# Three graph hops on one core: the last degrees of hop 1 summed ahead of the gathered rows, and the closing of the first phase shared out differently

## The chip, the core and the metric

One core of a Trainium2 chip runs the whole program. TensorE (PE) multiplies, VectorE (DVE) and ScalarE (ACT) work element by element, GpSimd (POOL) issues the indirect gathers, SyncE (SP) issues the plain loads and stores. The metric is the device time of one execution in microseconds; the time of a kernel is the median of its runs.

## What is computed

Two graph layers on 3125 nodes with 256 features, 50000 edges sorted by target. The first layer is one weighted aggregation; the second makes three hops with the degrees as norms.

```python
def _L0_gnn_ref(h, sym_norm, W, b, src, dst):
    hw = jnp.matmul(h, W)
    agg = jax.ops.segment_sum(hw[src] * sym_norm[:, None], dst, num_segments=n_nodes)
    return jax.nn.relu(agg + b)

def _L1_gnn_ref(x, W, b, src, dst):
    out_norm = jnp.clip(out_deg, 1.0, None) ** (-0.5)
    in_norm = jnp.clip(in_deg, 1.0, None) ** (-0.5)
    h = x
    for i in range(3):
        h = h * out_norm[:, None]
        h = jax.ops.segment_sum(h[src], dst, num_segments=N)
        h = h * in_norm[:, None]
        h = h @ W[i] + b[i]
        if i < 2:
            h = jax.nn.relu(h)
    return h

x = _layernorm(x + _L0_gnn_ref(x, edge_weight, L0_W, L0_b, src, dst))
x = _layernorm(x + _L1_gnn_ref(x, L1_W, L1_b, src, dst))
```

## The kernel before

The nodes make 25 tiles of 128 (`NT`). The edges are cut into 391 chunks of 128; eight chunks are a unit, two chunks are a block, so a unit has four blocks. Phase 0 (f = 0) is the first layer and goes over all 49 units. Each of the three hops (f = 1 to 3) has a dense part, for the first 1536 target nodes, as matmuls of hp with a matrix A that phase 0 built, and a sparse part of the last 15 units (`HOP_UNITS`). The last unit has seven chunks: its block 3 has one.

In the sparse part POOL gathers rows of hp_d (L594), 119 gathers in a hop, at most six blocks ahead of TensorE. TensorE multiplies them with one-hot matrices (`gather_block`, L1506) into psG (blocks 0 and 1) or psH (blocks 2 and 3); VectorE adds the two blocks of a pair into windows of acc (`hop_unit`, L1258). Hop 1 also sums the in-degrees: ahead of each pair TensorE multiplies the one-hots with ones (L1501), and VectorE adds the sums to the row indeg (L1262), which lies in the memory ring.

Tiles whose windows are complete leave the sparse part early (`TAILS`). TensorE multiplies acc by W (`lin`, L1432). VectorE scales and adds the bias (L1148), ScalarE makes an f32 value vv (L708) and its bf16 high part (L710), and three parts follow one another: the remainder on VectorE (`remainder`, L1106), the middle part on ScalarE (`middle`, L682), the low part on VectorE (`low_part`, L1111). SyncE then stores the tile's three parts into hp_d (L525). The next hop's first gather waits until all 25 tiles are stored. For the last tile of a hop the f32 value is made by VectorE (the helper v, L766).

Norms need degrees as columns. `turn` transposes a group of tiles of indeg by tiny f32 matmuls (L1561), `scale` clips and inverts them on VectorE (L1271, L1272), ScalarE takes the root (L742). The groups are in `DEGREES`; the last group, tiles 22 to 24, is turned behind the last unit, so hop 1 makes lin of tiles 22 to 24 there (`REST_1` = 22), where hops 2 and 3 make only tile 24 (`REST` = 24). POOL clears acc for the next hop in two steps, behind lin of tile 21 (L589) and behind the last lin (L591). In phase 0 ScalarE itself clears a tile of acc right after its middle part (L684).

Each engine runs its instructions in the order of the program; every wait is written out by hand. The order on TensorE in a unit is: block, share of the dense part, lin of the tiles that stand at this block, next block. A queue is held up by the first wait that is not met.

```python
lo, hi = TAILS.get(i, (0, 0))
return lo, min(hi, REST_1) if f == 1 else hi
...
pe.wait_ge(s["added"], HOP_UNITS * UB + UB)
if f == 1:
    pe.wait_ge(s["degs"], HOP_UNITS * UB + UB)
    turn(len(SCALED) - 1)
for t in range(REST_1 if f == 1 else REST, NT):
    lin(f, t, True).then_inc(s["lin"], 1)
```

Of the kernel before, what the change touches and what calls it, by code (L numbers as in the profile page):

```python
# [22 lines left out]
F32 = mybir.dt.float32  # L23
# [53 lines left out]
COUNTED = 3  # L77
REST_1 = 22
DEGREES = {6: (0, 12), 10: (12, 16), 11: (16, 19), 12: (19, 21), 13: (21, 22)}
DENSE_TILES = ND // P  # L80
assert DEGREES[6] == (0, DENSE_TILES)
SCALED = [*DEGREES.values(), (REST_1, NT)]
PADU = 2
# [26 lines left out]
def tails_in(f, i):  # L110

    lo, hi = TAILS.get(i, (0, 0))
    return lo, min(hi, REST_1) if f == 1 else hi

# [17 lines left out]
def gnn_program(nc, x, src_c, dst_c, wt_c, dst_r, w0, b0, w1, b1, out):  # L132
    ctx = ExitStack()
    with ctx:
# [37 lines left out]
        thr = sb("thr", [P, 2], F32)  # L172
        diag_rows = sb("diag_rows", [P, ND // P], F32)[0:ND // P, :]

# [122 lines left out]
        def share_degs(f, b):  # L297

            return share_bank(f, b // 2)[0:1, 2 * HALVES * W:2 * HALVES * W + 2 * W]

        s_turned = sem("s_turned")
        s_diag = sem("s_diag")
# [174 lines left out]
        def _(sp):  # L477
# [8 lines left out]
            for f in range(HOPS + 1):  # L486
# [3 lines left out]
                if f == 1:  # L490
                    sp.wait_ge(s_ind, 1)
                    sp.wait_ge(s["degs"], UB)
                    sp.dma_start(deg_rows, ring[0:1, 0:ND].rearrange("o (t d) -> o t d", d=P)).then_inc(s_turned, 16)

# [127 lines left out]
        def _(act):  # L622
# [55 lines left out]
            act.wait_ge(s_norm, 1)  # L678

            def middle(f, m):  # L680
                act.wait_ge(S[f]["rem"], m + 1)
                nc.scalar.copy(hp[:, m, 1, :], vv_of(f)[:, m % 4, :]).then_inc(S[f]["mid"], 1)  # L682
                if f == 0:
                    nc.scalar.copy(acc[:, :, m * P:(m + 1) * P],  # L684
                                   zcol[:, 0:1].unsqueeze(2).to_broadcast([P, HALVES, P])
                                   ).then_inc(S[1]["clear"], 1)

            def tail(f, steps):
# [4 lines left out]
                for t in steps:  # L693
# [4 lines left out]
                    a = t - 1  # L698
                    closing = 0 < f < HOPS and a == NT - 1
                    if closing:  # L700
                        middle(f, t - 2)
                    if not last and 0 <= a < NT:
# [4 lines left out]
                        if not closing:  # L707
# [3 lines left out]
                                             scale=scale).then_inc(s["vhi"], 1)  # L711
                    if not last and 0 <= t - 2 < NT and not closing:
                        middle(f, t - 2)

            tail(0, range(NT + 2))

            act.wait_ge(s_path, 1)
# [29 lines left out]
        def _(dve):  # L747
# [296 lines left out]
            def round_open(j):  # L1044
                with dve.If(j < 1):
                    dve.wait_ge(S[0]["added"], 1)
                    dve.wait_ge(s_adda, len(A_CLEARS))
                    dve.sem_inc(ROUND["added"], 1)
                    dve.sem_inc(ROUND["adda"], 1)
                dve.sem_inc(ROUND["open"], 1)  # L1050
# [62 lines left out]
            def tail(f, steps):  # L1113
# [5 lines left out]
                for step in steps:  # L1119
                    t = step  # L1120
                    closed = 0 < f < HOPS and t >= NT - 1
                    if closed and t == NT - 1:
                        remainder(f, t - 2)
                        low_part(f, t - 3)
                        remainder(f, t - 1)
# [40 lines left out]
                    if normed and t < NT:  # L1166
                        dve.wait_ge(s_dve, stats)
                        vec.bn_aggr(mv[:, k, :], bst[:, k, :]).then_inc(s["var"], 1)  # L1168
                    if not last and 0 <= step - 2 < NT and not closed:
                        remainder(f, step - 2)  # L1170
                    if not last and 0 <= step - 3 < NT and not closed:
                        low_part(f, step - 3)
                    if closed and step == NT:
                        low_part(f, NT - 3)
                        remainder(f, NT - 1)
                        low_part(f, NT - 2)
                        low_part(f, NT - 1)
# [70 lines left out]
            for f in range(1, HOPS + 1):  # L1248
                s = S[f]

                def hop_unit(r, u, q, between=None):
                    gst = starts(gtab, u * UB + UB, UB, NPAD)
                    for pair in (0, 2):
                        dve.wait_ge(r["done"], q * UB + UB + pair + 2)
                        for b in (pair, pair + 1):
                            dve.wait_ge(r["added"], q * UB + UB + b)
                            win = acc[:, :, bass.ds(gst[b], W)]
                            vec.tensor_tensor(win, win, share(f, b), ALU.add).then_inc(r["added"], 1)  # L1258
                            if f == 1:
# [60 lines left out]
                for i in range(HOP_UNITS):  # L1320

                    def between(pair):
                        split = UB - 2 if i == HOP_UNITS - 1 else UB - 1
                        tail_steps(tails_at(f, i, range(split, UB) if pair else range(split)))
                        if f == 1 and pair and i in DEGREES:
                            scale(SCALED.index(DEGREES[i]))

                    hop_unit(s, FIRST + i, i, between)
                    if i + 1 in EVACS:
                        dense_out(EVACS.index(i + 1), i + 1)  # L1330
                if f == 1:
                    scale(len(SCALED) - 1)
                tail_steps(range(REST_1 if f == 1 else REST, NT + 3))


        @block.tensor
        def _(pe):
# [146 lines left out]
            for f in range(1, HOPS + 1):  # L1484
                s = S[f]
                prev = S[f - 1]

                def gather_block(r, q, e, n, landed, u=0):

                    b = n % UB  # L1490
                    slots = slots_of(b, u)
                    pe.wait_ge(r["landed"][n % ROW_BLOCKS], landed)
                    if b % 2 == 0:
                        pe.wait_ge(r["hot"], e * 2 + b // 2 + 1)
                        pe.wait_ge(r["added"], q * UB + b + 2)
                        if f == 1:
                            pe.wait_ge(r["degs"], q * UB + b + 2)
                    if f == 1 and b % 2 == 0:
                        pair = hot_1[:, b * BC:(b + 2) * BC, :].rearrange("p (b c) w -> p b c w", c=BC)
                        for c in range(BC):  # L1500
                            mm(share_degs(f, b), ones_h[:, 0:1], pair[:, :, c, :], start=c == 0, stop=c == BC - 1)  # L1501
                    for h in range(HALVES):
# [61 lines left out]
                for i in range(HOP_UNITS):  # L1564
                    for b in range(UB):
# [4 lines left out]
                        for n in range(at, to):  # L1570
                            dense_tile(n)
                        at = to
                        for t in tails_at(f, i, (b,)):
                            if t == tails_in(f, i)[0]:
# [12 lines left out]
                pe.wait_ge(s["added"], HOP_UNITS * UB + UB)  # L1587
                if f == 1:
                    pe.wait_ge(s["degs"], HOP_UNITS * UB + UB)
                    turn(len(SCALED) - 1)  # L1590
                for t in range(REST_1 if f == 1 else REST, NT):
                    lin(f, t, True).then_inc(s["lin"], 1)
# [33 lines left out]
```

## Time and profile before

| | us |
|---|---|
| median of 3 runs | 1027.35 (1026.65 to 1027.55) |
| profiled execution | 1026.85 |
| its span | 1025.0 |
| PE busy | 914.2 (89%) |
| POOL busy | 746.4 (73%) |
| DVE busy | 627.0 (61%) |
| ACT busy | 228.4 (22%) |

Phase 0 lasts to about 530 us, the hops follow: hop 1 from 531, hop 2 from 700, hop 3 from 863. A share of busy time over the whole span says little here, since the phases have different limits. The page's chain shows what ended last; the timelines show the closings of the phases.

### The profile page before, as it was taken

Reading aid. Unit: us, or ns where it says so; the run is one execution under the profiler, and the core shown is the slowest. Engines: PE = TensorE matmul, PEld = TensorE weight load, DVE = VectorE, ACT = ScalarE, POOL = GpSimd, SP = SyncE. Lnnn points to the kernel's source line nnn. Section 1 sums busy time; section 2 is a strip of 40 time slices with the busy share of each in tenths; the row PEclk is TensorE's granted clock in tenths of the full one; section 3 lists DMA queues with packets and bytes.
Section 4 is the critical chain, followed back from the end, with each engine's and each line's share of the span. In section 5 each row is a group of like instructions: output and inputs, shape, how many; then the busy total and the mean of one; then the engine's idle time right before and its main releaser. Section 6 shows DMA issues by size and latency. Waiting matters only on the chain.

```text
span 1025.0 us, 18783 instructions
## 1 busy us (share of the span) xinstructions
PE 914.2 (89%) x6315; PEld 636.2 (62%) x6315; DVE 627.0 (61%) x2548; ACT 228.4 (22%) x516; POOL 746.4 (73%) x774
## 2 busy tenths in 40 slices
PE   4699999999999998978889999979999968999985
PEld 3699987777777777755644455654445654544653
DVE  8899887778888884688662224662122473222487
ACT  7422221123333320224330002341000252000011
POOL 7677777777777777777727777765777776777774
PEclk9999999999999999999799999989999999999999
DMA  5333333333333333467655555764555686555676
GB/s 160 94 101 102 103 99 97 98 99 103 103 102 105 99 103 105 145 185 220 197 178 158 159 157 166 203 187 145 158 159 156 189 241 195 158 158 160 195 231 190
DMA packets 68670, 152.84 MB, mean 149 GB/s; under 512 B 14896, under 2 KB 38694, under 8 KB 68568
## 3 DMA queue, kind: packets, MB, share of 16 engines
q0 software_dynamic: 41616, 121.49, 42.3%
q1 hardware_dynamic: 26952, 30.09, 8.9%
q8 instruction: 52, 0.85, 0.4%
q14 instruction: 50, 0.41, 0.1%
HBM read 130.29 MB, written 21.22 MB: 148 GB/s over the span
## 4 chain that ended last, share of the span: by engine, by line
PE 34%; POOL 32%; issue 12%; DVE 10%; DMA 10%; ACT 1%; DVEq 1%; ACTq 0%
POOL rows L559 20%; POOL rows L594 12%; PE psW L1532 8%; DMA rows<-hp_d,src 8%; PE psG L1351 5%; PE psW L1351 5%; PE psA L1432 5%; PE psA L1383 3%; PE psA L1532 3%; PE psH L1506 2%; PE psG L1506 2%; DMA rows<-x_in,src 1%; DVE bst L1161 1%; DMA hp_d<-hp 1%; DVE hp L1111 1%
## 5 line engine op out<-in xcount | busy, mean ns | idle before, releaser
L559 POOL DMA_INDIRECT rows<-x_in,src x391 | 389.3, 996 | 122.2 <-issue 114.2
L594 POOL DMA_INDIRECT rows<-hp_d,src x357 | 343.5, 962 | 135.9 <-issue 99.6
L1532 PE MATMUL psA<-A,hp 128*128 128x512 bf16 x900 | 208.5, 379 | 0.0
L1351 PEld LDWEIGHTS psW<-W,rows 128*128 128x128 f32 x780 | 165.8, 305 | 56.2 <-DMA rows<-x_in,src 28.8
L1351 PEld LDWEIGHTS psG<-W,rows 128*128 128x128 f32 x784 | 166.9, 305 | 51.7 <-DMA rows<-x_in,src 30.9
L1351 PE MATMUL psW<-W,rows 128*128 128x32 f32 (+1 forms) x780 | 164.9, 374 | 21.2 <-issue 8.2
L1351 PE MATMUL psG<-W,rows 128*128 128x32 f32 (+1 forms) x784 | 166.3, 374 | 15.7 <-DMA rows<-x_in,src 13.6
L638 ACT CAST hp<-psA 128x400 bf16<-128x400 f32 x200 | 92.5, 494 | 257.2 <-PE psA L1383 241.2
L1532 PEld LDWEIGHTS psA<-A,hp 128*128 128x128 bf16 x900 | 82.2, 98 | 86.5 <-issue 0.4
L1432 PE MATMUL psA<-W,acc 128*128 128x256 f32 x396 | 112.6, 413 | 11.2 <-DVE ring L1145 4.3
L1258 DVE TENSOR_TENSOR acc<-acc,psG 128x128 f32 x90 | 25.9, 288 | 155.6 <-PE psG L1506 144.8
L1383 PE MATMUL psA<-hp 128*128 128x400 bf16 x280 | 115.9, 517 | 0.0
L965 DVE TENSOR_SCALAR W<-iotw,edge_mem 128x32 f32<-128x32 f32 (+1 forms) x391 | 106.3, 326 | 4.0 <-issue 2.6
L1532 PE MATMUL psW<-A,hp 128*128 128x512 bf16 x450 | 105.5, 379 | 0.0
L993 DVE TENSOR_SCALAR hp<-iotm,edge_mem 128x400 bf16<-128x400 f16 x280 | 90.3, 322 | 0.0
L1432 PEld LDWEIGHTS psA<-W,acc 128*128 128x128 f32 x396 | 74.4, 202 | 23.5 <-issue 4.3
L1258 DVE TENSOR_TENSOR acc<-acc,psH 128x128 f32 x90 | 25.6, 285 | 103.1 <-PE psH L1506 99.0
L990 DVE TENSOR_SCALAR hp<-iotr,edge_mem 128x128 bf16<-128x128 bf16 x296 | 75.9, 258 | 0.0
L949 DVE TENSOR_TENSOR A<-A,hp 128x400 bf16 x200 | 71.5, 357 | 3.4 <-DVE A L949 2.2
L696 ACT ACTIVATE sd<-mv,epsc 128x1 f32<-128x1 f32 x50 | 14.7, 294 | 241.8 <-DVE mv L1168 241.8
L1532 PEld LDWEIGHTS psW<-A,hp 128*128 128x128 bf16 x450 | 40.7, 98 | 41.8
L1506 PEld LDWEIGHTS psG<-hot,rows 128*128 128x128 bf16 x1080 | 40.9, 99 | 36.7 <-DMA rows<-hp_d,src 24.9
(169 smaller groups left out, 851.0 us busy)
## 6 DMA issues: line engine op xcount, KB each, us to landing
hp_d<-hp SPq DMA_DIRECT2D x75, 192.0 KB, 3.0
rows<-x_in,src POOLq DMA_INDIRECT x391, 2.9
rows<-hp_d,src POOLq DMA_INDIRECT x357
x_d<-ring SPq DMA_DIRECT2D x25, 128.0 KB, 2.5
ring<-x_d SPq DMA_DIRECT2D x25, 128.0 KB, 3.8
ring<-x_in SPq DMA_DIRECT2D x24, 128.0 KB, 3.5
out<-ring SPq DMA_DIRECT2D x24, 128.0 KB, 3.8
W<-w_in SPq DMA_DIRECT2D x1, 768.0 KB, 5.2
```

What stands on the lines that cost most here:

```text
L559: pool.indirect_dma_start(row_slot(p, k), None, x, bass.IndirectOffsetOnAxis(ap=src[:, u * UC + k:u * UC + k + 1], axis=0)).then_inc(S[0][ ...
L594: pool.indirect_dma_start(rows[:, row_of(n, k), :], None, hp_d[(f - 1) % 2], bass.IndirectOffsetOnAxis(ap=column, axis=0)).then_inc(r["lan ...
L638: nc.scalar.copy(share_a[:, k, :], bank).then_inc(s_evac, 1)
L949: vec.tensor_tensor(win, win, share_a[:, k, :].rearrange("p (q d) -> p q d", d=WA), ALU.add).then_inc(s_adda, 1)
L965: return vec.tensor_scalar(hot_w[u % SETS][:, k, 0:width], iotw[:, 0:width], edge_tab[:, u, LOC, k:k + 1], edge_tab[:, u, WT, k:k + 1], AL ...
L990: last = vec.tensor_scalar(hot_r[p][:, k, :], iotr[:, :], edge_tab[:, u, SRCR, k:k + 1], None, ALU.is_equal)
L993: last = vec.tensor_scalar(hot_m[:, k, :], iotm[:, :], edge_tab[:, u, KEY, k:k + 1], None, ALU.is_equal)
L1351: last = mm(share(0, b)[:, h, 0:width], row_slot(p, k)[:, h * P:(h + 1) * P], hot_w[p][:, k, 0:width], start=k == slots[0], stop=k == slot ...
L1383: last = mm(joint_bank(b) if joint else build_banks(b)[k - slots[0]], hot_r[p][:, k, :], hot_m[:, k, :], start=first, stop=not joint or k ...
L1432: last = mm(lin_bank(f, t), lhs, rhs, start=h == 0, stop=last_step and h == HALVES - 1)
L1506: last = mm(share(f, b)[:, h, :], rows[:, row_of(n, k), at:at + P], hot_1[:, k, :], start=k == slots[0] and part == 0, stop=k == slots[-1] ...
L1532: last = mm(psD(g, h), hp[:, t, part, h * P:(h + 1) * P], A[:, t, g * GC:(g + 1) * GC], start=t == 0 and part == 0, stop=t == NT - 1 and p ...
```

## The change

In hop 1's last unit TensorE makes the degree sums of all four blocks at once, behind block 0 and ahead of the wait for block 1's rows, into a free part of psW[1]; VectorE adds them to indeg at the head of the unit. Behind block 1's matmuls TensorE turns tiles 22 to 24, and VectorE scales them between tiles 21 and 22. Lin of tiles 22 and 23 then stands inside the unit, as in the other hops, and only tile 24 is left behind it.

At the end of phase 0 VectorE makes the f32 value of tile 24, and the order of its remainders and low parts there is written out; ScalarE clears the tiles 23 and 24 of acc behind the middle part of tile 24. A further wait stands in a branch for inputs that need extra rounds. `REST_1` is renamed.

```diff
@@ ScalarE, middle and tail
-                if f == 0:
+                if f == 0 and m >= NT - 2:
+                    cleared.append(m)
+                elif f == 0:
                     nc.scalar.copy(acc[:, :, m * P:(m + 1) * P],
...
-                    closing = 0 < f < HOPS and a == NT - 1
-                    if closing:
+                    closing = f < HOPS and a == NT - 1
+                    if closing and f:
                         middle(f, t - 2)
...
-                    if not last and 0 <= t - 2 < NT and not closing:
+                    if not last and 0 <= t - 2 < NT and not (closing and f):
                         middle(f, t - 2)
             tail(0, range(NT + 2))
+            for m in cleared:
+                nc.scalar.copy(acc[:, :, m * P:(m + 1) * P], zcol[:, 0:1].unsqueeze(2).to_broadcast([P, HALVES, P])
+                               ).then_inc(S[1]["clear"], 1)
@@ VectorE, tail
                     if closed and step == NT:
+                        if f == 0:
+                            k = (NT - 1) % 4
+                            dve.wait_ge(s["nrm"], NT)
+                            v("ts", vv[:, k, :], xp[:, k, :], norm[:, 0, NT - 1:NT], None, ALU.mult)
+                            remainder(f, NT - 2)
                         low_part(f, NT - 3)
@@ VectorE, hop_unit
+                    ahead = f == 1 and isinstance(q, int) and q == HOP_UNITS - 1
+                    if ahead:
+                        dve.wait_ge(s_degp, 1)
+                        for b in range(UB):
+                            dve.wait_ge(r["degs"], q * UB + UB + b)
+                            win = indeg[:, bass.ds(gst[b], W)]
+                            vec.tensor_tensor(win, win, last_deg(b), ALU.add).then_inc(r["degs"], 1)
...
-                            if f == 1:
+                            if f == 1 and not ahead:
@@ VectorE, between
+                        if f == 1 and i == HOP_UNITS - 1 and not pair:
+                            tail_steps(tails_at(f, i, (0,)))
+                            scale(len(SCALED) - 1)
+                            tail_steps(tails_at(f, i, (1,)))
+                        else:
+                            tail_steps(tails_at(f, i, range(split, UB) if pair else range(split)))
...
-                if f == 1:
-                    scale(len(SCALED) - 1)
-                tail_steps(range(REST_1 if f == 1 else REST, NT + 3))
+                tail_steps(range(REST, NT + 3))
@@ TensorE, gather_block
+                    ahead = f == 1 and isinstance(q, int) and q == HOP_UNITS - 1
+                    if ahead and b == 1:
+                        pe.wait_ge(r["hot"], e * 2 + 2)
+                        pe.wait_ge(r["degs"], q * UB + UB)
+                        degree_pair(psW[1][0:1, 0:2 * W], 0)
+                        degree_pair(psW[1][0:1, 2 * W:4 * W], 2).then_inc(s_degp, 1)
                     pe.wait_ge(r["landed"][n % ROW_BLOCKS], landed)
...
@@ TensorE, the units of a hop
+                        if f == 1 and i == HOP_UNITS - 1 and b == 1:
+                            pe.wait_ge(s["degs"], HOP_UNITS * UB + UB)
+                            turn(len(SCALED) - 1)
                         for t in tails_at(f, i, (b,)):
...
-                if f == 1:
-                    pe.wait_ge(s["degs"], HOP_UNITS * UB + UB)
-                    turn(len(SCALED) - 1)
-                for t in range(REST_1 if f == 1 else REST, NT):
+                for t in range(REST, NT):
                     lin(f, t, True).then_inc(s["lin"], 1)
```

`degree_pair(to, b)` holds the two matmuls that stood in `gather_block` before, and `last_deg(b)` is the quarter of psW[1] for block b. `tails_in` gives hop 1 the same tiles as the others.

## Rows read from the trace of the kernel before

**Rows 1.** The page: the chain by engine, and POOL's hop gathers (busy, mean ns).

```profile
PE 34%; POOL 32%; issue 12%; DVE 10%; DMA 10%; ACT 1%; DVEq 1%; ACTq 0%
...
L594 POOL DMA_INDIRECT rows<-hp_d,src x357 | 343.5, 962 | 135.9 <-issue 99.6
```

**Rows 2.** Timeline, POOL, end of hop 1: start, us, engine, line, operation, [idle <-releaser].

```profile
681.15 0.95 POOL L594 DMA_INDIRECT rows<-hp_d,src  x1 [0.30 <-issue]
...
693.65 1.06 POOL L591 MEMSET acc<- 128x1152 f32 x1 [6.96 <-PE psA L1432]
700.17 0.95 POOL L594 DMA_INDIRECT rows<-hp_d,src  x1 [5.46 <-DMA hp_d<-hp]
```

**Rows 3.** Timeline, POOL, end of hop 2.

```profile
849.20 0.94 POOL L594 DMA_INDIRECT rows<-hp_d,src  x1 [0.30 <-issue]
...
862.84 0.95 POOL L594 DMA_INDIRECT rows<-hp_d,src  x1 [6.25 <-DMA hp_d<-hp]
```

**Rows 4.** Waits of POOL: line, waited for, us in total, times, longest.

```profile
POOL rows L594 <- DMA hp_d<-hp: 28.1, 3, 16.3
...
POOL rows L594 <- PE psH L1506: 5.2, 17, 0.3
```

**Rows 5.** Timeline, PE and DVE, closing of hop 1.

```profile
679.50 1.11 PE L1432 MATMUL psA<-W,acc 128*128 128x256 f32 x4
...
682.57 0.57 PE L1506 MATMUL psG<-hot,rows 128*128 128x64 bf16 x12 [1.96 <-DMA rows<-hp_d,src]
683.27 0.29 DVE L1258 TENSOR_TENSOR acc<-acc,psG 128x128 f32 x1 [3.36 <-PE psG L1506]
...
684.52 0.37 PE L1501 MATMUL psH<-hot,ones_h 128*1 128x128 bf16 x2 [1.38 <-DMA rows<-hp_d,src]
...
684.82 1.14 PE L1506 MATMUL psH<-hot,rows 128*128 128x64 bf16 x18
...
686.72 0.20 DVE L1262 TENSOR_TENSOR ring<-ring,psH 1x64 f32 x1
...
687.07 1.41 PE L1561 MATMUL psA<-ones,ring 1*128 1x1 f32 x6 [1.10 <-DVE ring L1262]
...
688.41 5.18 PE L1432 MATMUL psA<-W,acc 128*128 128x256 f32 x12
...
694.67 0.48 DVE L1148 SCALAR_TENSOR_TENSOR edge_mem<-psA,norm,b1s 128x256 f32<-128x256 f32 x1
...
695.18 0.35 DVE L766 TENSOR_SCALAR edge_mem<-edge_mem,norm 128x256 f32<-128x256 f32 x1
```

**Rows 6.** Timeline, DVE, closing of hop 2.

```profile
853.57 0.71 DVE L1258 TENSOR_TENSOR acc<-acc,psH 128x128 f32 x2 [0.36 <-PE psH L1506]
...
856.63 0.47 DVE L1148 SCALAR_TENSOR_TENSOR edge_mem<-psA,norm,b1s 128x256 f32<-128x256 f32 x1
```

**Rows 7.** Windows: us, busy of PE, PEld, DVE, ACT, POOL, PEclk, DMA, GB/s.

```profile
682.00:683.00 1.00, 0.43 (x12) 0.42 (x12) 0.00 (x0) 0.00 (x0) 1.00 (x2) 0.95 0.99 315
...
693.00:694.00 1.00, 1.00 (x6) 0.57 (x5) 1.00 (x4) 0.92 (x3) 0.35 (x1) 0.93 0.15 46
```

**Rows 8.** Timeline: first degree matmuls of hop 1, a turn, a gather.

```profile
536.98 0.27 PE L1501 MATMUL psG<-hot,ones_h 128*1 128x128 bf16 x2 [2.01 <-DMA rows<-hp_d,src]
...
660.91 0.82 PE L1561 MATMUL psA<-ones,ring 1*128 1x1 f32 x6
...
670.09 1.45 POOL L594 DMA_INDIRECT rows<-hp_d,src  x1 [0.30 <-issue]
```

**Rows 9.** The chain at the end of phase 0: start, us, what.

```profile
526.46 0.41 ACT ring L708
...
527.57 0.30 ACT acc L684
```

**Rows 10.** Timeline of PE in phase 0; the chain in hop 2.

```profile
490.27 1.08 PE L1351 MATMUL psW<-W,rows 128*128 128x64 f32 x8 [3.11 <-issue]
...
782.65 2.59 PE psW L1532 x12
```

More of the change, by code:

```diff
@@ L77 @@
 COUNTED = 3
-REST_1 = 22
+LAST_DEGREES = 22
 DEGREES = {6: (0, 12), 10: (12, 16), 11: (16, 19), 12: (19, 21), 13: (21, 22)}
@@ L81 @@
 assert DEGREES[6] == (0, DENSE_TILES)
-SCALED = [*DEGREES.values(), (REST_1, NT)]
+SCALED = [*DEGREES.values(), (LAST_DEGREES, NT)]
 PADU = 2
@@ L112, in tails_in @@
     lo, hi = TAILS.get(i, (0, 0))
-    return lo, min(hi, REST_1) if f == 1 else hi
+    return lo, hi
 def tails_at(f, i, blocks):
@@ L172, in gnn_program @@
         thr = sb("thr", [P, 2], F32)
-        diag_rows = sb("diag_rows", [P, ND // P], F32)[0:ND // P, :]
+        diag_rows = sb("diag_rows", [P, DENSE_TILES], F32)[0:DENSE_TILES, :]
         iotm = sb("iotm", [P, MN], F16)
@@ L299, in share_degs, with last_deg @@
             return share_bank(f, b // 2)[0:1, 2 * HALVES * W:2 * HALVES * W + 2 * W]
+        def last_deg(b):
+            return psW[1][0:1, b * W:(b + 1) * W]
+        s_degp = sem("s_degp")
         s_turned = sem("s_turned")
@@ L492, in _ @@
                     sp.wait_ge(s["degs"], UB)
-                    sp.dma_start(deg_rows, ring[0:1, 0:ND].rearrange("o (t d) -> o t d", d=P)).then_inc(s_turned, 16)
+                    sp.dma_start(deg_rows, ring[0:1, 0:DENSE_TILES * P].rearrange("o (t d) -> o t d", d=P)).then_inc(s_turned, 16)
                 slots = res if last else xin
@@ L678, in _ @@
             act.wait_ge(s_norm, 1)
+            cleared = []
             def middle(f, m):
@@ L1047, in round_open @@
                     dve.wait_ge(s_adda, len(A_CLEARS))
+                    dve.wait_ge(S[0]["done"], UB)
                     dve.sem_inc(ROUND["added"], 1)
@@ L1120, in tail @@
                     t = step
-                    closed = 0 < f < HOPS and t >= NT - 1
-                    if closed and t == NT - 1:
+                    closed = f < HOPS and t >= NT - 1
+                    if closed and f and t == NT - 1:
                         remainder(f, t - 2)
@@ L1168, in tail @@
                         vec.bn_aggr(mv[:, k, :], bst[:, k, :]).then_inc(s["var"], 1)
-                    if not last and 0 <= step - 2 < NT and not closed:
+                    if not last and 0 <= step - 2 < NT and (not closed or f == 0 and step == NT - 1):
                         remainder(f, step - 2)
-                    if not last and 0 <= step - 3 < NT and not closed:
+                    if not last and 0 <= step - 3 < NT and (not closed or f == 0 and step == NT - 1):
                         low_part(f, step - 3)
                     if closed and step == NT:
+                        if f == 0:
[3 more added lines that the diff above has]
+                            remainder(f, NT - 2)
                         low_part(f, NT - 3)
@@ L1323, in between @@
                         split = UB - 2 if i == HOP_UNITS - 1 else UB - 1
-                        tail_steps(tails_at(f, i, range(split, UB) if pair else range(split)))
+                        if f == 1 and i == HOP_UNITS - 1 and not pair:
[4 more added lines that the diff above has]
+                            tail_steps(tails_at(f, i, range(split, UB) if pair else range(split)))
                         if f == 1 and pair and i in DEGREES:
@@ L1486, in _, with degree_pair @@
                 prev = S[f - 1]
+                def degree_pair(to, b):
+                    pair = hot_1[:, b * BC:(b + 2) * BC, :].rearrange("p (b c) w -> p b c w", c=BC)
+                    for c in range(BC):
+                        last = mm(to, ones_h[:, 0:1], pair[:, :, c, :], start=c == 0, stop=c == BC - 1)
+                    return last
                 def gather_block(r, q, e, n, landed, u=0):
@@ L1495, in gather_block @@
                         pe.wait_ge(r["added"], q * UB + b + 2)
-                        if f == 1:
+                        if f == 1 and not ahead:
                             pe.wait_ge(r["degs"], q * UB + b + 2)
[L1498 to L1501, printed above, removed]
+                            degree_pair(share_degs(f, b), b)
                     for h in range(HALVES):
@@ L1587, in _ @@
                 pe.wait_ge(s["added"], HOP_UNITS * UB + UB)
-                if f == 1:
-                    pe.wait_ge(s["degs"], HOP_UNITS * UB + UB)
-                    turn(len(SCALED) - 1)
-                for t in range(REST_1 if f == 1 else REST, NT):
+                for t in range(REST, NT):
                     lin(f, t, True).then_inc(s["lin"], 1)
```

## The prediction

> **What bounds the kernel now.** I read the chain that ended last first, then the waits of GpSimd (POOL), then the timelines of the places that the change touches, and the granted clock there.
>
> In the chain [rows 1] TensorE (PE, 34%) and POOL (32%) lead, and POOL's part is its gathers. There are 357 of them in the three hops, 119 in each, and they lie 0.95 + 0.30 = 1.25 us apart, which makes 149 us. Hop 2 issues its own from 700.17 to 850.14 [rows 2, 3], 150 us: a hop lasts as long as POOL needs to issue its gathers. Its 17 waits on matmuls into psH are 0.3 us at most. What it does wait for is the turn from phase to phase: three waits for the last store into hp_d, 28.1 us together [rows 4]. The reader is to see that whatever brings that store forward should move all that follows by as much.
>
> Two such turns are touched: the end of hop 1 and the end of phase 0. From the start of hop 1's last gather (681.15) to hop 2's first (700.17) pass 19.02 us [rows 2]. The end of hop 2, which has no degrees, runs the same closing in 862.84 - 849.20 = 13.64 us [rows 3]. Hop 1 is 5.4 us behind it, and [rows 5] show where. The last gather matmuls end at 685.96 and the adds at 686.92. Then TensorE makes the turn of three columns (1.41) and three tiles of lin in a row (5.18), and VectorE's last tile starts at 694.67, 7.75 after the adds. In hop 2 [rows 6] the adds end at 854.28 and the last tile starts at 856.63, 2.35 later, as tiles 22 and 23 had gone ahead.
>
> The clock matters too: from 682.9 to 693.1 TensorE is granted 1.2 instead of 2.4 GHz [rows 7], after it had waited 1.96 us for rows. The turn's six matmuls take 1.41 us there and 0.82 at 2.4 GHz [rows 8]; one lin takes 5.18 / 3 = 1.73, and so 0.86 at 2.4 GHz when another instruction follows it.
>
> **Part 1: the degrees of hop 1's last unit.** Four degree matmuls and four adds to indeg change place; only waits are added. On TensorE the matmuls go between block 0's lin (ends 680.61) and block 1's rows (in at 682.57 [rows 5]). Two take 0.27 [rows 8], four 0.54, in a gap of 1.96. Block 0 no longer has its pair ahead of it, so they are done near 681.1. The cover is the wait for rows; without it they would cost 0.54. VectorE's new wait at the head of the last unit holds up the adds of pair 0, which need block 1 in any case (they start at 683.27, after 3.36 us of idleness). The four adds of 0.20, each waiting for the one before, take 0.8 to 1.0 us and end near 682.2, before block 1's matmuls. Two of them per pair leave the path.
>
> One price has to be bounded: these adds run beside POOL's last gather (681.15 to 682.10). POOL's issue took 1.45 instead of 0.95 at 670.09 [rows 8], with VectorE busy beside it, so the last one may take 0.50 longer. I take nothing: block 3, which alone needs its rows, waits for TensorE longer than that (part 2). The Trainium skill, "SBUF — State Buffer", section "Who interferes with whom", says that a VectorE instruction with two SBUF inputs contends with a GpSimd instruction that reads SBUF, and one with at most one SBUF input, outside the two-port modes, does not. By that rule the adds, which have one input in PSUM, cost the gather nothing, and by the 0.50 the sum is the same; no row here sets the two apart.
>
> **Part 2: turn and lin in the new order, at 2.4 GHz.** Block 1 ends at 682.57 + 0.45 = 683.0. The turn of tiles 22 to 24 waits for the degree adds, done by then; with 0.3 us to start it ends at 683.0 + 0.3 + 0.82 = 684.1. Lin 22: 685.0. Block 2's rows are in at 684.52, so it now waits 0.5 and ends at 685.35. Lin 23: 686.2. Block 3, half as many matmuls: 686.6. Two adds without degrees (0.71 in [rows 6]): 687.4, that is 0.5 later than now. Between them VectorE fits tile 21, the two short steps of the turn, and tile 22. Lin 24 lies beside the 2.35 us that hop 2's closing needs after its adds, so the last tile starts near 689.9 instead of 694.67: **4.7 us** earlier. POOL's second clear (1.06, at 693.65 [rows 2]) waits for the last lin and moves with it; it ends before the store has landed and costs nothing, else 1.06. The landing stays uncertain: POOL starts 700.17 - 694.67 = 5.50 after the last tile in hop 1 and 862.84 - 856.63 = 6.21 in hop 2. I take the middle, 0.35 worse than now: **4.35 us**, between 4.0 and 4.7. The two closings as a whole bound it from above: 5.4 with no turn on the path, 4.6 with one of 0.82.
>
> That the clock holds is a choice. It fell after a wait of 1.96 us, but held at 536.98 after one of 2.01 [rows 8]. The degree matmuls cut the wait to some 1.5, and turn and lin 22 fill the next one (1.38 before 684.52). So it is more likely to hold than not.
>
> **Part 3: the end of phase 0.** Now ScalarE makes the last f32 value and clears a tile of acc between the parts that lead to the last store; in the chain they hold it up for 0.41 and 0.30 [rows 9], 0.7 together. The change takes both off that path. On VectorE the f32 value is one more step ahead of the last remainders; the nearest row is hop 1's own closing, where it takes 0.35 [rows 5]. 0.7 - 0.35 = **0.35 us** earlier, between 0 (VectorE's chain sets the end) and 0.7 (its step is hidden). The two clears come behind the parts, at 0.3 to 0.4 each; hop 1's adds need them, and its first matmul starts at 536.98 [rows 8], 9 us behind the clear of [rows 9]: covered. POOL stands in its longest wait here (16.3 [rows 4]). The added wait in the rounds is in code that these inputs do not run: nothing.
>
> **Sum.** 4.35 + 0.35 = 4.7 us. The profiled execution took 1026.85 us (span 1025.0 and 1.85 around it), 0.5 under the median of 1027.35; the change makes 1022.15 of it, and 1022.65 against the median. A measurement of this kernel can tell about 0.2%, 2.05 us, from no change.
>
> **Rivals.**
> 1. *The clock falls again* as at 682.9. Then the turn (1.41 and 0.2 to start) and lins of 1.8 stand ahead of blocks 2 and 3: 683.15 + 1.6 + 1.8 + 0.6 + 1.8 + 0.5 = 689.45. The adds end at 690.3, the last tile starts at 692.65, 2.0 earlier; less up to 0.35 of landing, plus 0.35 of phase 0, and if the clock comes back on the way up to 3.5: 1023.85 to 1025.35. For it: the same wait for rows comes first. Against it: the wait is shorter, and the next is gone.
> 2. *The shift is eaten in hop 2*, because TensorE, not POOL, sets its pace. Then only phase 0's part or nothing is kept: 1027.0 to 1027.35. For it: 17 of POOL's gathers start within 0.3 us of a done matmul [rows 4], and matmuls lead the chain from 782.65 [rows 10]. Against it: none waits longer than that, and TensorE's work in hop 2 starts behind hop 1's last lin and so moves with it.
> 3. *Slower: TensorE's instructions come late at a worse place.* At 490.27 TensorE stood still for 3.11 us though it waited for nothing that the profile shows [rows 10]. The change shifts its code from hop 1's last unit on. If such a stop falls where matmuls lead hop 2, it costs 3.1 and, if the clock falls behind it for 10 us as in [rows 7], up to 5 more. It decides from 4.7 + 2.05 = 6.75 on; with all 8.1 the time is 1027.35 - 4.7 + 8.1 = 1030.75. Against it: no hop of the trace has such a stop of TensorE.
>
> **How the numbers follow.** Forecast 0.56, rival 1 0.26, rival 2 0.12, rival 3 0.06. The forecast's own bounds are 4.0 + 0 and 5.4 + 0.7: 1021.25 to 1023.35. The range takes in rival 1 as well (0.82 together): 1021.25 to 1025.35. Faster by over 0.2%: the forecast and nearly all of rival 1, 0.80; within: rival 2 and the rest, 0.14; slower: 0.06.
>
> **What the profile will show.** From hop 1's last gather to hop 2's first near 14.65 us instead of 19.02 (17.0 would be rival 1); 2.4 GHz granted from 682 to 693; one lin behind the last adds; no degree matmul ahead of blocks 0 and 2 of the last unit; the last tile 2.35 after the adds. Phase 0's last store 0.35 earlier. Hop 2 still 150 us; if it is longer by the gain, rival 2 holds. I am wrong above all if the clock falls, or if the last store hangs on something other than the last tile.

## The result, and the profile after

The changed kernel takes **0.9963 of the time before, 95% interval [0.9952, 0.9975]**: a median of 1024.96 us over 21 runs (1019.43 to 1029.93), with the kernel before at 1028.94 beside it (1025.10 to 1031.02). Against the 1027.35 of the prediction that is 1023.55, or 3.8 us gained where 4.7 were forecast; the interval reaches from 2.6 to 4.9. The profiled execution took 1022.12 us with a span of 1020.3, 4.7 less than the 1025.0 of the one profile before; two single executions don't measure the gain.

POOL's hop gathers on the page (busy, mean ns), against [rows 1]:

```profile
L599 POOL DMA_INDIRECT rows<-hp_d,src x357 | 344.2, 964 | 134.9 <-issue 98.1
```

POOL's waits (line, waited for, us in total, times, longest), against [rows 4]:

```profile
POOL rows L599 <- DMA hp_d<-hp: 27.0, 3, 15.2
...
POOL rows L599 <- PE psH L1543: 5.8, 19, 0.3
```

The gathers cost what they did, and no wait for a matmul became longer. Hop 2 lasts 845.13 - 695.90 = 149.23 us from its first to its last gather (149.03 in [rows 2, 3]). Now the closing of hop 1, against [rows 2, 5]; the timeline gives start, us, engine, line, operation and [idle <-releaser]:

```profile
681.55 0.38 PE L1519 MATMUL psW<-hot,ones_h 128*1 128x128 bf16 x4
682.07 1.23 DVE L1277 TENSOR_TENSOR ring<-ring,psW 1x64 f32 x4 [0.47 <-PE psW L1519]
682.46 0.95 POOL L599 DMA_INDIRECT rows<-hp_d,src  x1 [0.30 <-issue]
682.91 0.52 PE L1543 MATMUL psG<-hot,rows 128*128 128x64 bf16 x12 [0.97 <-DMA rows<-hp_d,src]
683.36 0.82 PE L1598 MATMUL psA<-ones,ring 1*128 1x1 f32 x6
684.12 1.13 PE L1460 MATMUL psA<-W,acc 128*128 128x256 f32 x4
685.61 0.52 PE L1543 MATMUL psH<-hot,rows 128*128 128x64 bf16 x12 [0.37 <-DMA rows<-hp_d,src]
685.97 1.11 PE L1460 MATMUL psA<-W,acc 128*128 128x256 f32 x4
...
687.38 0.70 DVE L1283 TENSOR_TENSOR acc<-acc,psH 128x128 f32 x2 [0.35 <-PE psH L1543]
688.14 1.13 PE L1460 MATMUL psA<-W,acc 128*128 128x256 f32 x4 [0.88 <-DVE acc L1283]
...
690.43 0.48 DVE L1161 SCALAR_TENSOR_TENSOR edge_mem<-psA,norm,b1s 128x256 f32<-128x256 f32 x1
695.90 0.95 POOL L599 DMA_INDIRECT rows<-hp_d,src  x1 [5.51 <-DMA hp_d<-hp]
```

From the last gather to hop 2's first pass 695.90 - 682.46 = **13.44 us, where there were 19.02**. Read in three pieces: last gather to the end of the adds 5.62 (688.08), adds to the last tile 2.35 (690.43), last tile to the gather 5.47. Before they were 5.77, 7.75 and 5.50. Of the 5.58 less, 5.40 are in the middle piece, where two lins and the turn have gone. The granted clock, against [rows 7] (PEclk is the third value from the end):

```profile
682.00:683.00 1.00, 0.09 (x3) 0.10 (x4) 0.62 (x3) 0.63 (x2) 0.69 (x2) 1.00 0.81 237
...
693.00:694.00 1.00, 1.00 (x6) 0.48 (x5) 0.76 (x2) 0.00 (x0) 0.00 (x0) 1.00 0.86 301
```

TensorE was granted 2.4 GHz through this closing, and the turn takes 0.82 where it took 1.41.

The chain of work that ended last shows what leads it (start, us, what):

```profile
683.56 0.30 DVE acc L1283
...
687.04 0.50 ACT edge_mem L717
...
688.00 0.48 DVE edge_mem L1161
...
690.43 0.49 DVE edge_mem L1161
...
693.01 2.62 DMA hp_d<-hp
```

From block 1's adds on it is VectorE and ScalarE that hand the tiles on; not one piece of TensorE lies on it until the store. In the kernel before, the chain of work that ended last goes through TensorE behind the last adds:

```profile
687.07 1.41 PE psA L1561 x6
688.48 3.73 PE psA L1432 x8
...
692.23 0.49 DVE edge_mem L1148
...
694.67 0.49 DVE edge_mem L1148
```

The turn and the lins of tiles 22 and 23 (eight matmuls) stand on it for 1.41 + 3.73 = 5.14 us; from tile 23's start to the last tile's it is 2.44 there and 2.43 in the kernel after. So the middle piece shrank by what TensorE had in it.

At the end of phase 0, timeline of the kernel before (two rows), and of the one after:

```profile
526.01 0.32 SPq L516 DMA_DIRECT2D x_d<-ring  x1
...
530.78 0.94 POOL L594 DMA_INDIRECT rows<-hp_d,src  x1 [16.34 <-DMA hp_d<-hp]
```

```profile
526.75 0.32 SPq L521 DMA_DIRECT2D x_d<-ring  x1
...
528.16 0.98 DVE L1124 TENSOR_TENSOR hp<-ring,hp 128x256 bf16<-128x256 f32 x2
528.59 0.71 ACT L726 COPY acc<-zcol 128x256 f32<-128x256 f32 x2
...
531.29 0.94 POOL L599 DMA_INDIRECT rows<-hp_d,src  x1 [15.22 <-DMA hp_d<-hp]
```

From the store of the last x tile (SyncE, into x_d) to hop 1's first gather it was 4.77 us and is 4.54. The two clears lie behind the last parts and hold up nothing.

### The profile page after: what moved, and what is told of

It is laid out like the page before. It is cut to its first block, busy times and chain, and to the rows that moved or that the text cites. A ratio compares the mean times of both kernels' runs of the same rounds, so it can differ in the third digit from the quotient of the medians.

```text
span 1020.3 us, 18727 instructions
## 1 busy us (share of the span) xinstructions
PE 914.1 (90%) x6257; PEld 636.1 (62%) x6315; DVE 628.6 (62%) x2549; ACT 228.3 (22%) x515; POOL 748.5 (73%) x774
## 4 chain that ended last, share of the span: by engine, by line
PE 40%; POOL 27%; DVE 11%; issue 11%; DMA 10%; DVEq 1%; ACT 0%
POOL rows L564 20%; PE psW L1569 9%; PE psA L1569 8%; DMA rows<-hp_d,src 7%; POOL rows L599 7%; PE psW L1379 5%; PE psG L1379 5%; PE psA L1460 4%; PE psA L1411 3%; PE psH L1543 2%; PE psG L1543 2%; DMA rows<-x_in,src 2%; DVE bst L1174 1%; DVE W L977 1%; DVE hp L1124 1%
## 5 line engine op out<-in xcount | busy, mean ns | idle before, releaser
L1569 PE MATMUL psA<-A,hp 128*128 128x512 bf16 x864 | 204.1, 381 | 2.0 <-issue 0.2
L1569 PE MATMUL psW<-A,hp 128*128 128x512 bf16 x428 | 102.9, 379 | 1.2
L1543 PEld LDWEIGHTS psH<-hot,rows 128*128 128x128 bf16 x1062 | 40.7, 99 | 37.2 <-DMA rows<-hp_d,src 25.7
```

The costliest lines, as they stand in the source:

```text
L1543: last = mm(share(f, b)[:, h, :], rows[:, row_of(n, k), at:at + P], hot_1[:, k, :], start=k == slots[0] and part == 0, stop=k == slots[-1] ...
L1569: last = mm(psD(g, h), hp[:, t, part, h * P:(h + 1) * P], A[:, t, g * GC:(g + 1) * GC], start=t == 0 and part == 0, stop=t == NT - 1 and p ...
```

## The experiments

All closings are read as above, each from one profile. "Adds", "tile" and "gather" are the three pieces, in us; ratios are to the kernel before beside it.

| kernel | ratio [95%] | hop 1's closing: adds + tile + gather | hop 2's closing |
|---|---|---|---|
| before | | 5.77 + 7.75 + 5.50 = 19.02 | 13.64 |
| after | 0.9963 [0.9952, 0.9975] | 5.62 + 2.35 + 5.47 = 13.44 | 14.90 |
| hop1_only | 0.9971 [0.9952, 0.9990] | 7.08 + 2.35 + 5.49 = 14.92 | 15.08 |
| phase0_only | 1.0000 [0.9985, 1.0015] | 5.12 + 7.74 + 5.48 = 18.34 | 14.34 |
| carry | 0.9995 [0.9974, 1.0016] | 6.12 + 2.35 + 10.12 = 18.59 | 14.58 |
| clock_fill | 1.0009 [0.9991, 1.0027] | 5.29 + 7.74 + 5.47 = 18.50 | 16.60 |
| degs_only | 0.9998 [0.9974, 1.0023] | 4.51 + 6.91 + 5.51 = 16.93 | 16.01 |
| lins_behind | 0.9998 [0.9978, 1.0017] | 5.44 + 6.30 + 5.61 = 17.35 | 15.85 |
| close_order | 0.9966 [0.9945, 0.9987] | 7.18 + 2.16 + 7.14 = 16.48 | 14.20 |
| close_fill | 0.9956 [0.9929, 0.9984] | 6.03 + 1.32 + 7.05 = 14.40 | 13.56 |
| fill_only | 0.9955 [0.9934, 0.9976] | 6.62 + 2.35 + 5.48 = 14.45 | 13.49 |
| fill_both | 0.9973 [0.9955, 0.9991] | 6.62 + 1.31 + 7.01 = 14.94 | 14.11 |

**One part alone.** hop1_only is the change without its edits at the end of phase 0; phase0_only is the kernel before with these edits alone.

```diff
@@ hop1_only, ScalarE and VectorE (from after)
-                if f == 0 and m >= NT - 2:
-                    cleared.append(m)
-                elif f == 0:
+                if f == 0:
...
-                    closed = f < HOPS and t >= NT - 1
+                    closed = 0 < f < HOPS and t >= NT - 1
```

> The change without its part at the end of phase 0: only hop 1's last degrees, turn and lins are moved. By my theory the turn from hop 1 to hop 2 carries nearly all: last gather of hop 1 to first gather of hop 2 13.4 to 14.7 us instead of 19.02, the whole kernel 4.3 to 5.3 us under the one before (ratio near 0.9955), and the end of phase 0, from the last norm step to the end of the last low part, 3.15 us as before. By the rival that hop 2 eats the shift, hop 2's 149 us grow by the 4 to 5 us and the ratio is above 0.999.

> The kernel before with the part at the end of phase 0 alone. By my theory the stretch from the last norm step of phase 0 to the end of its last low part goes from 3.15 to 2.8 us and nothing else moves: hop 1's closing stays at 19 us, the whole gains 0.3 us, which the times can't tell from none (ratio 0.998 to 1.001). By the rival that VectorE's chain sets that end the stretch stays at 3.15.

Hop 1's part alone carries the gain. Phase 0's part can't be told from nothing in the time, but its stretch is shorter wherever the part is in: last x store to first gather is 4.77, 4.76 and 4.86 in before, clock_fill and hop1_only, which lack it, and 4.42 to 4.54 (mean 4.51) in the nine that have it. The first three have a mean of 4.80, so it is 0.29 us. Read as the expectation has it, from the last norm step to the end of the last low part, it is 3.15 in before, clock_fill and hop1_only, 2.82 in phase0_only and 2.83 in after: the rival by which it stays at 3.15 is out.

hop1_only also shows what happens when the clock falls ahead of the new steps (timeline):

```profile
684.71 2.06 PE L1458 MATMUL psA<-W,acc 128*128 128x256 f32 x4
686.70 0.58 PE L1517 MATMUL psW<-hot,ones_h 128*1 128x128 bf16 x4
...
687.42 1.23 DVE L1275 TENSOR_TENSOR ring<-ring,psW 1x64 f32 x4 [2.84 <-PE psW L1517]
688.70 0.82 PE L1596 MATMUL psA<-ones,ring 1*128 1x1 f32 x6 [0.88 <-DVE ring L1275]
```

Block 0's lin took 2.06 instead of 1.11, the degree matmuls came late, and the turn waited 0.88 for the degree adds: here these stand on the path. fill_only has the same (lin 2.05, a wait of 0.54). Still the last tile comes 2.35 behind the adds.

**Does an earlier store carry through hop 2?** POOL pauses ahead of hop 2's first gather, in the changed kernel.

```diff
                 pool.wait_ge(prev["hpd"], 16 * NT)
+                if f == 2:
+                    for n in range(8):
+                        pool.memset(pause[:, :], 0.0).then_inc(s_pause, 1)
+                        pool.wait_ge(s_pause, n + 1)
```

> The changed kernel with a pause on GpSimd between the landing of hop 1's last store and hop 2's first gather: eight clears of a spare buffer, one after another, some 4.5 us. It measures what a microsecond at this place is worth. By my theory it is worth one: the kernel is 4.3 to 5 us slower than the changed one, about the time before (ratio 0.999 to 1.001 against the kernel before). By the rival that TensorE sets hop 2's pace, hop 2 gets shorter by most of the pause, and the kernel stays near 0.996.

Timeline of carry, POOL:

```profile
696.13 4.60 POOL L621 MEMSET pause<- 128x512 f32 x8 [5.29 <-DMA hp_d<-hp]
701.00 0.95 POOL L601 DMA_INDIRECT rows<-hp_d,src  x1 [0.27 <-POOL pause L621]
```

The gather starts 10.12 us behind the last tile, where 5.48 are usual, so the pause puts it off by 4.64. Hop 2 stays at 148.61, and the ratio goes from 0.9963 to 0.9995: no gain is left that the times can tell from nothing. That is 3.3 us in the time for the 4.64 put in; the two intervals take in both less and more, and it is hop 2's unchanged length that shows that the store's time is carried: the hop neither makes up for it nor eats it.

**Is it the clock that the degree matmuls hold?** The kernel before, with five zero matmuls in the wait for block 1's rows.

```diff
+                    if f == 1 and isinstance(q, int) and q == HOP_UNITS - 1 and b == 1:
+                        for _ in range(5):
+                            mm(psW[1][:, :], zeros[:, :], A[:, 0, 0:GC], start=True, stop=True)
                     pe.wait_ge(r["landed"][n % ROW_BLOCKS], landed)
```

> The kernel before with five 512-column matmuls of zeros (1.07 us at 2.4 GHz) put into TensorE's wait for block 1's rows in hop 1's last unit, and nothing moved: it separates the clock's share of the gain from that of the order. If the clock is held by less waiting, turn and three lins after the last adds take 0.82 + 0.86 + 0.86 + 1.11 = 3.65 us instead of 6.59 and the closing of hop 1 goes from 19.0 to about 16.1; the rest of the gain to 13.4 is then the order's. If the order is all, the closing stays at 19 us. If the clock falls in spite of the fill, the granted clock shows 1.2 GHz from about 683 on and nothing is gained.

Timeline of clock_fill, PE:

```profile
682.33 1.24 PE L1494 MATMUL psW<-A,zeros 128*128 128x512 bf16 x5
684.25 0.53 PE L1509 MATMUL psG<-hot,rows 128*128 128x64 bf16 x12 [0.68 <-DMA rows<-hp_d,src]
686.33 0.27 PE L1504 MATMUL psH<-hot,ones_h 128*1 128x128 bf16 x2 [1.55 <-DMA rows<-hp_d,src]
...
688.34 1.41 PE L1564 MATMUL psA<-ones,ring 1*128 1x1 f32 x6 [1.11 <-DVE ring L1262]
689.68 5.00 PE L1432 MATMUL psA<-W,acc 128*128 128x256 f32 x12
```

With the first wait filled, block 1 ran at 2.4 GHz (0.53). The clock fell later, at 687.2, behind a wait of 1.55 for block 2's rows and just ahead of the 1.11 for the adds; turn and lins were as slow as in [rows 5]. Filling that one wait held the clock over it and gained nothing. So the work put into that wait doesn't by itself explain the held clock of the kernel after, which also has no wait for rows over 0.37 left between block 1 and the adds. Nor does a shorter wait for block 1's rows: in carry TensorE waited 1.99 us for them, as long as in [rows 5], and 2.4 GHz were granted through that closing.

So this run does not part the clock's share from that of the order, as the clock fell in every profile of the order of before. An estimate from the 0.82 of [rows 8] and the 0.86 for a lin, half of the 1.73 in [rows 5]: at 2.4 GHz the 5.14 us of turn and two lins would have been 0.82 + 2 x 0.86 = 2.54. About half of what the middle piece lost would then be work that was slow, and half work that stood there at all; no run shows the order of before with the clock held.

**Which of the moves gains?** degs_only makes the degrees ahead, and leaves the turn and lins of tiles 22 to 24 behind the unit. lins_behind turns inside the unit, and leaves the lins behind it.

```diff
@@ both (from after)
-    return lo, hi
+    return lo, min(hi, LAST_DEGREES) if f == 1 else hi
...
-                for t in range(REST, NT):
+                for t in range(LAST_DEGREES if f == 1 else REST, NT):
                     lin(f, t, True).then_inc(s["lin"], 1)
@@ degs_only as well
+                if f == 1:
+                    pe.wait_ge(s["degs"], HOP_UNITS * UB + UB)
+                    turn(len(SCALED) - 1)
```

> Of the change in hop 1 only the degree sums ahead of the rows; the turn and lin of tiles 22 to 24 stay behind the last unit (phase 0's part is in). By my theory the path loses two adds (0.2 us), and with the wait for block 1's rows cut the clock may hold for turn and lins: closing of hop 1 at 18.8 us if it falls, 15.9 to 16.3 if it holds. A rival that the gain comes from the degrees themselves expects 14 to 15 us here.

> The change with the turn inside the unit but lin of tiles 22 and 23 behind it as before. Behind the last adds stand three lins (2.8 us at 2.4 GHz) in place of one. If the turn on the path is what mattered, the closing of hop 1 is near 13.5 to 14 us as in the changed kernel; by my theory VectorE's last tile then waits for the third lin, and the tiles 22 and 23 come late as well: 15.5 to 16 us with the clock held, 17 and more if it falls.

Timelines, PE, degs_only and then lins_behind:

```profile
687.60 1.00 PE L1595 MATMUL psA<-ones,ring 1*128 1x1 f32 x6 [0.88 <-DVE acc L1283]
688.53 4.32 PE L1457 MATMUL psA<-W,acc 128*128 128x256 f32 x12
```

```profile
690.13 4.64 PE L1460 MATMUL psA<-W,acc 128*128 128x256 f32 x12 [0.88 <-DVE acc L1283]
```

The chain of lins_behind:

```profile
690.13 3.79 PE psA L1460 x8
```

Three lins behind the adds keep the last tile 6.3 to 6.9 behind them, and TensorE fell to 1.2 GHz in both (lins of 1.44 and 1.55 on the mean). Their closings are 2.1 and 1.7 below the 19.02, which the times can't tell from nothing. lins_behind came out as expected with the clock fallen (17 and more); degs_only's 16.93 lies between its two forecasts, as the clock fell only behind the turn's start, for some 3 us. In lins_behind the first two lins stand on the chain for 3.79 us, behind them the 2.44 from tile 23 to the last tile. Degrees ahead and turn inside are only the way to what gains: two lins taken from behind the adds. How much they would still cost there with the clock held, these two don't show.

**A better closing.** Since VectorE and ScalarE lead the chain, close_order puts a low part and a remainder behind the last tile's first step, so that this comes earlier, in hops 1 and 2.

```diff
@@ VectorE, tail (ScalarE's middle parts follow)
                         remainder(f, t - 2)
-                        low_part(f, t - 3)
-                        remainder(f, t - 1)
...
                                 v("ts", vv[:, k, :], xp[:, k, :], norm[:, 0, t:t + 1], 0.0, ALU.mult, ALU.max)
+                                low_part(f, t - 3)
+                                remainder(f, t - 1)
```

close_fill adds four zero matmuls ahead of four waits for rows at the end of hop 2; fill_only has these without the new order; fill_both has both, at the end of hop 1 too.

```diff
+                    if f == 2 and isinstance(q, int) and (q, b) in ((HOP_UNITS - 2, 2), (HOP_UNITS - 2, 3),
+                                                                     (HOP_UNITS - 1, 0), (HOP_UNITS - 1, 1)):
+                        for _ in range(4):
+                            mm(psW[1][:, :], zeros[:, :], A[:, 0, 0:GC], start=True, stop=True)
                     pe.wait_ge(r["landed"][n % ROW_BLOCKS], landed)
```

> The changed kernel with a further step in the closings of hops 1 and 2: VectorE makes the last tile and its f32 value ahead of the low part of tile 21 and the remainder of tile 23, and ScalarE makes tile 23's f32 value and high part ahead of tile 21's middle part. If the wait of 0.27 us for ScalarE and the order behind the last adds are what is late next, from the last adds to the end of the last low part pass 4.3 us instead of 4.9 in both closings and the kernel gains another 1 us; if TensorE's last lin is late next, nothing.

> The same, with four 512-column matmuls of zeros ahead of the wait for rows of the last four blocks but two of hop 2 (0.86 us each). In hop 2's closing the clock fell in the changed kernel (847 to 850.6). If such waits drop it and filling holds it, hop 2's last gather to hop 3's first is 13 us or less instead of 14.9, with 2.4 GHz granted all through; if the fill comes in the way of rows that have landed, it is longer.

> The changed kernel with four zero matmuls of 512 columns ahead of four waits for rows at the end of hop 2, and VectorE's and ScalarE's order left as the change has it. Nothing of the computation is left out; the added matmuls write zeros to a part of PSUM that nobody reads. If the clock alone made hop 2's closing 13.56 us long in the kernel with both edits, this one shows no 1.2 GHz there and a closing of 13.6 to 14.0; its last tile stands 2.35 behind the adds, as in the changed kernel, if that distance is VectorE's order. If the order alone did it, the closing stays at 14.5 to 15. Time: 0.995 to 0.998 of the kernel before.

> Both edits, with the zero matmuls at the end of hop 1 as well (in hop 1's last unit they stand ahead of the degree matmuls of block 1). Nothing of the computation is left out. If the filled waits hold 2.4 GHz, hop 1's closing is 13 to 13.6 us and hop 2's near 13.6, and the time is 0.994 to 0.996 of the kernel before. If the fill delays the degree matmuls by its own 0.85 to 1.2 us and the turn waits for the degree adds, hop 1's closing is 14.5 or more and the time 0.996 to 0.998.

Timeline of close_fill, DVE and POOL, and of fill_only, at the end of hop 2:

```profile
851.44 0.71 DVE L1285 TENSOR_TENSOR acc<-acc,psH 128x128 f32 x2 [0.94 <-PE psH L1549]
...
853.46 0.48 DVE L1161 SCALAR_TENSOR_TENSOR edge_mem<-psA,norm,b1s 128x256 f32<-128x256 f32 x1
...
860.52 0.95 POOL L599 DMA_INDIRECT rows<-hp_d,src  x1 [6.07 <-DMA hp_d<-hp]
```

```profile
854.45 0.71 DVE L1283 TENSOR_TENSOR acc<-acc,psH 128x128 f32 x2 [0.62 <-PE psH L1547]
...
857.51 0.48 DVE L1161 SCALAR_TENSOR_TENSOR edge_mem<-psA,norm,b1s 128x256 f32<-128x256 f32 x1
...
862.99 0.95 POOL L599 DMA_INDIRECT rows<-hp_d,src  x1 [5.53 <-DMA hp_d<-hp]
```

The order moves the last tile 1.04 us up (1.31 behind the adds instead of 2.35), and the store lands later behind it: 7.06 instead of 5.48. From the adds to the gather it is 8.37 against 7.83, so the order loses 0.5 us, where close_order's expectation had a gain of 1 us; the steps are the same, only behind the tile instead of ahead of it. An earlier last tile is worth nothing if what the store needs is put behind it.

With the filled waits TensorE was granted 2.4 GHz at the end of hop 2 in all three profiles that have them, with closings of 13.49 to 14.11 (mean 13.72; 13 or less was expected of close_fill). The nine without all have a stretch at 1.2 GHz there, with 13.64 to 16.60 (mean 15.02; close_order among them). That the clock alone makes the difference is not shown: of the 1.41 us between fill_only's 13.49 and after's 14.90, 0.77 lies behind the last tile, as the last store itself took 2.63 us in the one chain and 3.40 in the other, and before had 13.64 with a fallen clock. In hop 1 of fill_both the clock was kept too, but there the zero matmuls stand on the chain ahead of the degree matmuls, and the adds ended 6.62 behind the last gather: the second case of its expectation (14.5 or more). **fill_only has the lowest ratio, 0.9955 [0.9934, 0.9976]**; it beats the kernel before, but the intervals don't tell it from the change itself, so whether the fill pays in time stays open.

## Where the prediction was right and where not, point by point

**POOL's gathers set the hops; the store carries.** Shown: hop 2 took 148.5 to 149.5 us from first to last gather in every profile, and in carry the gain was gone. Rival 2 is refuted.

**Part 2, 4.35 us.** One profile gives 5.58, which overstates it, since closings of one and the same order differ by 1.5 us. With the order of before there are three: 19.02, 18.34 and 18.50, mean 18.62. With the order of after there are four: 13.44, 14.92, 14.45, and carry's 18.59 less its 4.64, 13.95; mean 14.19. That makes 4.4 us, and with the 0.29 of phase 0 some 4.7, as forecast; the timed 3.8 has this in its interval. The forecast of 14.65 for the closing stands among the measured ones. The term was not mis-sized by more than the runs can tell, but that it comes so near is in part luck: on the means the adds came 0.97 later where 0.5 was forecast (5.39 with the order of before, 6.36 with that of after), the landing 0.0 later where 0.35 was taken off, and the two misses nearly cancel. Inside the term:
- *Adds 0.5 later than now.* Not in the profile after: 5.62 behind the last gather, before 5.77. The rows of block 1 were in 0.45 after the last gather's start, where [rows 5] have 1.42: in the chain their landing took 4.37 (5.10 in carry), which no run explains, and the gather of 1.17 below put the last one 0.2 later. In the other three profiles with this order the adds were 6.12 to 7.08 behind, that is later than before. The spread lies ahead of block 1's adds: these start 1.10, 2.04, 2.37 and 2.83 behind the last gather in after, carry, fill_only and hop1_only, and from there to hop 2's first gather it is 11.9 to 12.3 in all four (carry's without its 4.64).
- *The path is TensorE's.* Not in the profile after: in the chain VectorE and ScalarE carry tiles 21 to 24, and lins that are done in time cost nothing. It is TensorE's where the lins inside the unit are slow: in close_order, with TensorE's order as in after, lin of tile 23 ran at 1.2 GHz, the chain goes through turn, lins and blocks to the last adds (7.18 behind the last gather), and the last tile waited 0.77 for its lin.
- *Four degree adds in 0.8 to 1.0 us, done near 682.2.* They took 1.23, with some 0.1 us between one and the next, and ended at 683.30. Block 1's matmuls ended at 683.43, so the cover held by 0.13 us; in hop1_only and fill_only it didn't.
- *The last tile 2.35 behind the adds.* Exactly, in each of the four.
- *Landing 0.35 later.* No: 5.47 to 5.50 from the last tile to the gather in all of before, after, hop1_only, phase0_only, clock_fill and fill_only in hop 1. The 6.21 of [rows 3, 6] is not the order's: fill_only shows 5.48 in hop 2 as well, with a shorter last store (2.63 against the 3.40 of after, which has 6.25).
- *POOL's last gather may take 0.50 longer beside the degree adds.* It took 0.95, as did the last one of degs_only, carry and lins_behind. The gather before it took 1.17 (timeline after, POOL and DVE):

```profile
680.92 0.41 DVE L1124 TENSOR_TENSOR hp<-edge_mem,hp 128x256 bf16<-128x256 f32 x1
680.99 1.17 POOL L599 DMA_INDIRECT rows<-hp_d,src  x1 [0.30 <-issue]
```

There VectorE's low part, with two inputs in SBUF, lies over the gather's start. The Trainium skill ("SBUF — State Buffer", section "Who interferes with whom") says that such an instruction contends with a GpSimd one that reads SBUF, and one with at most one SBUF input, outside the two-port modes, doesn't. The trace agrees on the degree adds (0.95 beside them), and on the low part in part only: in lins_behind a gather took 0.95 though steps with two such inputs began 0.26 us into it. Over the 357 hop gathers of after, each of the 27 that took over 1.05 us has a step with two such inputs over its start.

**Rival 1, the clock falls.** Both sides occur. After and carry show no 1.2 GHz in this closing; hop1_only and fill_only had it ahead of the turn, from 683.9 to 687.3, and close_order behind it, from 688.3 to 695.1 (and before, from 678.1 to 681.5). Its closing of 16.48 is near the 17.0 that the rival gave, but about 0.5 of it is VectorE's other order (8.37 against 7.83 above). Windows of fill_only:

```profile
683.00:684.00 1.00, 0.71 (x6) 0.36 (x5) 1.00 (x4) 0.40 (x2) 0.70 (x2) 0.97 0.75 195
684.00:685.00 1.00, 1.00 (x13) 1.00 (x14) 0.97 (x5) 0.41 (x1) 0.69 (x2) 0.50 0.82 273
```

So the 0.56 against 0.26 was a choice between two things that one order of TensorE's work shows in different executions; that the profile after got the good one is luck. The Trainium skill ("TensorE: Matmul & The Clock Gate", section "What's actually happening") says that what the gate goes by runs freely and doesn't start anew with a kernel, so that the point of a change varies between runs. The profiles fit that: one order, and falls ahead of the turn, behind it, or not at all. That the degree matmuls hold the clock, as the prediction argued from the shorter wait, is not shown; clock_fill, and carry's wait of 1.99 with the clock held, speak against it.

**Part 3, 0.35 us.** Shown in the stretch as 0.29 (0.32 up to the last low part), not in the time. The covers held: the clears ended at 529.30, ahead of hop 1's first gather.

**Rival 3, an instruction stop.** Not seen: in the three hops the longest gap of TensorE that a profile puts down to no wait is 1.16 us, at the end of hop 3. The one gap of VectorE over 2 us in hops 1 and 2 that the profile after puts down to none is a wait all the same (timeline after, PE and DVE):

```profile
753.44 0.52 PE L1543 MATMUL psG<-hot,rows 128*128 128x64 bf16 x12 [0.57 <-DMA rows<-hp_d,src]
754.10 0.71 DVE L1283 TENSOR_TENSOR acc<-acc,psG 128x128 f32 x2 [4.47 <-issue]
```

The matmuls that these adds need end at 753.96, 0.14 ahead of them, and for the pairs on either side VectorE waits 3.66 and 3.62 for its matmuls. POOL's issues at 753.56 and 754.81 are 1.25 us apart, as ever.

## What to carry to other kernels

Where one engine issues at a fixed pace and stops only between phases, cost a change by what it does to the last store of a phase, and split that closing into pieces that can be compared between phases; the neighbour that already had the better order (hop 2 here) gave the 2.35 to within 0.01 us. Find out which engine hands the last tiles on before moving work of another: taking steps from behind the last wait gained here, and changing the order of steps that all have to be done before the store didn't. Judge a closing by several executions, as one of them can be off by more than the term that is sought.

## What the runs showed of the hardware

The same closing took 13.44 to 14.92 us in four profiles (carry's without its pause), with the granted clock at 2.4 GHz throughout in two of them and at 1.2 for some 3 us in the other two, though the order of TensorE's work in it was the same; hop 2's closing, which no edit of the change touches, took 13.64 to 16.60 without filled waits, and every one of those profiles has a stretch at 1.2 GHz there. With 0.8 to 1.0 us of zero matmuls ahead of four of the last six waits for rows it was at 2.4 GHz in three of three. A wait of 1.96 us for rows came just ahead of a fall (before, 682.9); behind waits of 2.01 (before, 536.98) and 1.99 (carry) there was none. And every hop gather of the profile after that took over 1.05 instead of 0.95 us had a VectorE step with two inputs in SBUF over its start.
